# A quiet first stage, a halved last element, and the second layer's first slot filled by a product

## The edit

In stage one the loads of the first two experts' weights are issued one element earlier, the stores that clear the second layer's slots are issued after the sixth element's mix, GpSimd issues its scatter ahead of the next layernorm's work in its loop, VectorE normalises for the gate at the end of the loop's step, and TensorE turns for the gate after the projection and forms the logits one element later. In stage three the last element's 16 heads are carried through copy, transposes and projection in two halves, the first among the remaining heads; its gate takes the raw rows, with the layernorm applied to the logits afterwards (`wless` holds minus the column sums of the gate's weights). At the start of stage four the first slot's rows without the last element's are loaded early and turned and shifted by a product with 0s and 1s; the last element's rows are added in the same PSUM banks by a product with a matrix of 0s and 1s (`into`), made on VectorE from the positions.

```diff
@@ -373,8 +381,9 @@
                 load_ctx(b + 4)
                 if b == 0:
                     empty_slots(0)
-                elif b > 1:
-                    load_expert(0, b - 2, b - 2)
+                elif b < 3:
+                    load_expert(0, b - 1, b - 1)
+            sp.wait_ge(S["o_ps"], 6)
             empty_slots(1)
 
             def load_tokens(k, s, u):
...
@@ -483,7 +492,13 @@
                 if b == 3:
                     sp.wait_ge(S["q_xT"], B)
                     load_second(1, 1, 1)
-            load_slots(1)
+            sp.wait_ge(R[1]["put0"], 16 * (1 + B))
+            sp.wait_ge(R[1]["put1"], 16 * (1 + B - 2))
+            sp.dma_start(xtok[0][0:HALF[1]].rearrange("p g d -> p (g d)"), slots[1][:, 0]).then_inc(S["early_in"], 16)
+            sp.wait_ge(R[1]["put1"], 16 * (1 + B))
+            load_tokens(1, 1, 1)
+            sp.wait_ge(F[1]["xT_ps"], 1)
+            load_tokens(1, 0, 0)
             load_slots_rest(1)
             for u in range(2):
...
@@ -610,10 +627,6 @@
             for b in range(B):
                 if b:
                     rsqrt(1, b - 1)
-                if b + 3 < B:
-                    rsqrt(0, b + 3)
-                if b + 2 < B:
-                    tokens_bias(b + 2)
                 if b == 4:
                     for k in range(2):
                         for u in range(2):
@@ -621,6 +634,10 @@
                     pool.wait_ge(S["emptied0"], 16 * (NE - 2))
                 if b > 3 and b % 2 == 0:
                     scatter_route(b // 2 - 2)
+                if b + 3 < B:
+                    rsqrt(0, b + 3)
+                if b + 2 < B:
+                    tokens_bias(b + 2)
             rsqrt(1, B - 1)
             for r in (2, 3, 4):
                 scatter_route(r)
...
@@ -691,16 +715,20 @@
                     place_hot(b - 1)
                 if early:
                     max_parts(b + 1, 0)
+                if b == 4:
+                    ranks_row()
                 if late:
                     place_weight(b - 1, 1 - u)
                     place_row(b - 1, 1 - u)
                     scatter(b - 1, 1 - u)
                     place_seen(b - 1)
             rsqrt(3, B - 1)
-            place_hot(B - 1)
-            place_weight(B - 1, 1)
-            place_row(B - 1, 1)
-            scatter(B - 1, 1)
+            place_hot(LAST)
+            place_weight(LAST, 1)
+            pool.wait_ge(R[1]["place"], 4 * LAST + 2)
+            pool.wait_ge(R[1]["row2"], B)
+            pool.wait_ge(S["early_in"], 16)
+            scatter(LAST, 1)
...
@@ -866,13 +896,11 @@
                 mix(b)
                 if b + 2 < B:
                     tokens_turn(b + 2)
+                project(b)
                 if b:
                     gate_turn(b - 1)
-                project(b)
-                if b == B - 1:
-                    gate_ranks(2)
-                if b:
-                    gate_logits(b - 1)
+            gate_ranks(2)
+            gate_logits(B - 2)
             pe.wait_ge(S["wk_in"], 16)
             pe.wait_ge(S["s_exp"], B)
             keys(0, 0)
...
@@ -904,6 +932,24 @@
                                   ident[0:m, 0:m])
                 last.then_inc(F[k]["xT_ps"], 1)
 
+            def first_columns():
+
+                n, m = CAPS[1], HALF[1]
+                pe.wait_ge(S["early_in"], 16)
+                pe.wait_ge(S["consts_made"], 6)
+                for c in range(DC):
+                    for g in range(2):
+                        mm(bank[c][:, 0:n], xtok[0][0:m, g, c * P:(c + 1) * P], shift[:, (1 - g) * m:(1 - g) * m + n],
+                           start=(g == 0), stop=False)
+
+            def last_columns():
+
+                n = CAPS[1]
+                pe.wait_ge(S["made"], 4)
+                for c in range(DC):
+                    last = mm(bank[c][:, 0:n], xrow[0][1][:, c * P:(c + 1) * P], into, start=False, stop=True)
+                last.then_inc(F[1]["xT_ps"], 1)
+
             def slot_up(k, s, u, it, results_of=None):
 
                 pe.wait_ge(F[k][f"w1_in{u}"], 16 * (it + 1))
...
@@ -964,8 +1012,7 @@
                         slot_down(0, s, u, s // 2)
                     return
                 slot_up(k, 0, 0, 0)
-                slot_tokens(k, 1, 1, 0)
-                slot_down(k, 0, 0, 0)
+                slot_down(k, 0, 0, 0, lambda: slot_tokens(k, 1, 1, 0))
                 slot_up(k, 1, 1, 0, 0)
                 slot_tokens(k, 2, 0, 1)
                 slot_down(k, 1, 1, 0)
...
@@ -1109,9 +1162,32 @@
                     last = mm(bank[7][0:T, D:2 * D], oT[:, c, :], wT[:, WO, c, :], start=(c == 0), stop=(c == 1))
                 last.then_inc(S["e_y"], 1)
 
+            def half_tokens(o):
+
+                pe.wait_ge(S["h_out"], LAST + o + 1)
+                for q in (2 * o, 2 * o + 1):
+                    last = tr(bank[7][0:T, q * P:(q + 1) * P], outT[:, q, :], ident[:])
+                last.then_inc(S["h_outT"], 1)
+
+            def half_turn(o):
+                pe.wait_ge(S["h_o"], LAST + o + 1)
+                if o:
+                    pe.wait_ge(S["e_oTs"], LAST + o)
+                tr(bank[1][:, o * T:(o + 1) * T], oa[:, o * P:(o + 1) * P], ident[0:T, 0:T]).then_inc(S["e_oT"], 1)
+
+            def half_project(o):
+                pe.wait_ge(S["e_oTs"], LAST + o + 1)
+                last = mm(bank[2][0:T, 0:D], oT[:, o, :], wT[:, WO, o, :], start=(o == 0), stop=(o == 1))
+                if o:
+                    last.then_inc(S["e_y"], 1)
+
             def choice_turn(b, u):
-                pe.wait_ge(LN[3]["xn"], nth(3, b))
...
                         if i == 3:
                             queries(3)
-            keep_clock(2)
-            out_tokens(B - 1, 1)
-            pe.wait_ge(S["h_rinv"], B)
             keep_clock(1, 5)
-            out_turn(B - 1, 1)
+            half_tokens(1)
             keep_clock(2, 5)
-            out_project(B - 1, 1)
-            keep_clock(12, 5)
-            choice_turn(B - 1, 1)
+            half_turn(1)
+            keep_clock(1, 5)
+            half_project(1)
             keep_clock(2, 5)
-            choice_logits(B - 1, 1)
+            choice_turn(LAST, 1)
+            keep_clock(2, 5)
+            choice_logits(LAST, 1)
+            keep_clock(8, 5)
+            choice_ranks(LAST, 1)
+            first_columns()
             keep_clock(10, 5)
-            choice_ranks(B - 1, 1)
-            keep_clock(34, 5)
+            last_columns()
             experts(1)
             slot_results(1, NE - 1, 1)
 
...
@@ -1631,8 +1732,6 @@
                     residual(b - 1)
                 if b + 1 < B:
                     row_max(b + 1)
-                if b:
-                    gate_norm(b - 1)
                 if b > 3 and b % 2 == 0:
                     route_weight(b // 2 - 2)
                     route_place(b // 2 - 2)
@@ -1643,6 +1742,8 @@
                     moments(0, b + 3)
                 if b + 2 < B:
                     tokens_norm(b + 2)
+                if b:
+                    gate_norm(b - 1)
                 if b > 2 and b % 2:
                     route_best(b // 2 - 1)
                     route_hot(b // 2 - 1)
...
@@ -1662,7 +1763,12 @@
 
             def slot_tokens(k, s, u):
                 dve.wait_ge(F[k]["xT_ps"], s + 1)
-                v.tensor_copy(flat(xsT[k][u]), bank[0][:, 0:DC * CAPS[k]]).then_inc(F[k]["xT_sb"], 1)
+                if k and isinstance(s, int) and s == 0:
+                    v.tensor_copy(xsT[1][0][:, 0], bank[0][:, 0:CAPS[1]])
+                    v.tensor_copy(xsT[1][0][:, 1], bank[1][:, 0:CAPS[1]]).then_inc(F[1]["xT_sb"], 1)
+                    dve.wait_ge(F[1]["x_in0"], 16)
+                else:
+                    v.tensor_copy(flat(xsT[k][u]), bank[0][:, 0:DC * CAPS[k]]).then_inc(F[k]["xT_sb"], 1)
                 if not (isinstance(s, int) and s < 2):
...
@@ -1806,6 +1914,35 @@
                 dve.wait_ge(R[1]["g_ps"], b + 1)
                 hop(v.tensor_tensor(logit[:], bank[3][0:T, GATE2:GATE2 + NE], gate_b[:, 1, :], ALU.add))
 
+            def choose_raw():
+
+                dve.wait_ge(R[1]["g_ps"], B)
+                dve.wait_ge(LN[3]["rstd"], nth(3, LAST))
+                dve.wait_ge(R[1]["put1"], (B // 2 - 1) * 32 + 16)
+                link(v.scalar_tensor_tensor(raw[:], wless[:], lmv[3][:, 1, 0:1], bank[3][0:T, GATE2:GATE2 + NE],
+                                            ALU.mult, ALU.add))
+                hop(v.scalar_tensor_tensor(logit[:], raw[:], rstd[3][:, 1:2], gate_b[:, 1], ALU.mult, ALU.add))
+
+            def place_last():
+
+                dve.wait_ge(R[1]["row"], B - 1)
+                hopped(LAST, 7)
+                v.scalar_tensor_tensor(ra[:], topi[:, 0:2], float(CAPS[1]), rs[:], ALU.mult, ALU.add)
+                link(v.tensor_scalar(keep[:], rs[:], float(CAPS[1]), FAR, ALU.is_ge, ALU.mult))
+                v.tensor_tensor(pos[1][:], ra[:], keep[:], ALU.add).then_inc(R[1]["row"], 1)
```

(128 more changed lines are left out.)

2 lines of the change are left out of this document (added).

## What the kernel has to compute

```python
x = x + attention_0(layernorm(x), ctx, ctx, lens)     # one head; masked where both positions reach lens
x = x + experts_0(layernorm(x))                       # 8 experts, the best one for each token, gelu
x = x + attention_1(layernorm(x), ctx)                # 16 heads of 16, own Wq, Wk, Wv, Wo
x = x + experts_1(layernorm(x))                       # 8 experts, the best two for each token:
    logits = t @ gate_w + gate_b;  p, i = top_k(softmax(logits), 2);  p = p / sum(p)
    rank = cumsum of the tokens that chose an expert, in token order
    a token is kept by an expert while rank <= C = int(1.25 * 896 / 8) = 140
    out[token] += p * (relu(t @ w1[e] + b1[e]) @ w2[e] + b2[e])
```

## Where the time went without the edit

| | before |
|---|---|
| median of 3 runs | 424.47 us (424.46 to 427.24) |
| the profiled execution, its time / its span | 423.68 us / 421.9 us |
| TensorE busy | 384.4 us (91%) |
| VectorE, ScalarE, GpSimd busy | 184.3, 178.2, 134.3 us |
| granted TensorE clock, mean over the span | 0.972 |
| granted clock, 46 to 52 us / 52 to 58 us / 58 to 64 us | 0.85 / 0.58 / 1.00 |
| granted clock, 338 to 341 us / 341 to 348 us / 348 to 358 us | 0.88 / 0.56 / 1.00 |
| the DMA engines' busy share, 28 to 34 / 34 to 40 / 40 to 46 / 46 to 52 us | 0.69 / 0.98 / 0.94 / 0.43 |

### Profiler output for the unedited kernel

One profiled execution on the slowest core, in us unless ns is written; L12 is line 12 of the kernel. 1 busy time (PEld: TensorE's weight loads), 2 busy tenths in 40 slices (PEclk: granted clock), 3 DMA queues, 4 the chain that ended last, 5 costly groups with the idle time before them and its releaser, 6 DMA issues.

```text
span 421.9 us, 8787 instructions
## 1 busy us (share of the span) xinstructions
PE 384.4 (91%) x3289; PEld 325.7 (77%) x3289; DVE 184.3 (44%) x594; ACT 178.2 (42%) x487; POOL 134.3 (32%) x310
## 2 busy tenths in 40 slices
PE   6998699999999999968799999999998979999990
PEld 3766565899999998745687788788875669999990
DVE  4357337641122221358886686768652101112100
ACT  1433223633434333334575566656563013344330
POOL 3643434001111111122521544453354402323432
PEclk9999879999999999989999999999999969999996
DMA  7989501556596999344399976796300016898811
GB/s 261 376 293 381 207 22 35 169 203 208 192 262 217 275 255 205 83 109 143 87 319 227 237 169 162 193 245 151 80 16 3 12 41 227 297 277 293 250 20 14
DMA packets 34314, 76.11 MB, mean 180 GB/s; under 512 B 10899, under 2 KB 22429, under 8 KB 30046
## 3 DMA queue, kind: packets, MB, share of 16 engines
q1 hardware_dynamic: 30398, 70.42, 56.1%
q0 software_dynamic: 3712, 4.73, 4.8%
q10 hardware_dynamic: 160, 0.37, 0.3%
HBM read 61.81 MB, written 14.93 MB: 182 GB/s over the span
## 4 chain that ended last, share of the span: by engine, by line
PE 73%; DVE 8%; DMA 6%; POOL 4%; issue 3%; ACT 3%; SPq 1%; POOLq 0%; DVEq 0%; ACTq 0%
PE bank L917 17%; PE bank L927 16%; PE bank L1058 4%; PE bank L1091 4%; PE bank L796 4%; PE bank L1076 4%; PE bank L1079 4%; PE bank L776 3%; PE bank L718 3%; DMA slot_tokens<-xpair,pos 2%; PE bank L817 2%; PE bank L1109 2%; PE bank L945 2%; DVE head_max L1845 2%; PE bank L842 2%
## 5 line engine op out<-in xcount | busy, mean ns | idle before, releaser
L917 PE MATMUL bank<-queries_rest,w 128*128 128x168 f32 (+1 forms) x512 | 74.8, 302 | 0.6 <-DVE queries_rest L1665 0.6
L917 PEld LDWEIGHTS bank<-queries_rest,w 128*128 128x128 f32 x512 | 71.2, 197 | 1.0 <-issue 1.0
L1420 ACT ACTIVATE probsT<-bank 125x336 f32<-125x336 f32 x128 | 56.5, 450 | 34.5 <-PE bank L1079 32.8
L1845 DVE TENSOR_REDUCE head_max<-bank 112x1 f32<-112x375 f32 x128 | 65.9, 540 | 9.2 <-PE bank L1058 8.8
L927 PE MATMUL bank<-query_split,w 128*128 128x168 f32 (+1 forms) x512 | 69.9, 295 | 0.0
L927 PEld LDWEIGHTS bank<-query_split,w 128*128 128x128 f32 x512 | 68.2, 190 | 2.0
L1335 ACT ACTIVATE query_split<-bank,small 128x168 f32<-128x168 f32 (+1 forms) x128 | 42.9, 386 | 41.4 <-PE bank L917 41.0
L1677 DVE TENSOR_SCALAR xpair<-bank,slot_meta 84x256 f32<-84x256 f32 (+1 forms) x32 | 13.9, 475 | 90.7 <-PE bank L945 90.7
L1058 PE MATMUL bank<-key_stack,query_stack 128*112 128x375 bf16 x128 | 42.5, 339 | 3.7 <-DVE head_max L1845 2.5
L1079 PEld LDWEIGHTS bank<-query_stack,key_stack 128*125 128x125 bf16 x384 | 42.1, 137 | 2.7
L530 POOL DMA_INDIRECT expert_rows<-xpair,slot_ids x16 | 15.1, 941 | 84.5 <-DVE xpair L1677 82.1
(11 more groups left out here) (196 smaller groups left out, 556.5 us busy)
## 6 DMA issues: line engine op xcount, KB each, us to landing
w<-in_L_up SPq DMA_DIRECT2D x16, 1024.0 KB, 5.5
w<-in_L_down SPq DMA_DIRECT2D x16, 1024.0 KB, 6.1
key_stack<-key_parts SPq DMA_DIRECT2D x32, 281.2 KB, 5.1
key_parts<-key_split SPq DMA_DIRECT2D x8, 562.5 KB, 8.7
ctx<-in_ctx_rows SPq DMA_DIRECT2D x8, 384.0 KB, 6.2
key_stack<-key_parts SPq DMA_DIRECT2D x16, 187.5 KB, 5.0
query_stack<-query_parts SPq DMA_DIRECT2D x32, 84.0 KB, 4.3
ctxT<-in_ctx_cols SPq DMA_DIRECT2D x1, 1500.0 KB, 15.1
```

The source lines that it names most:

```text
L917: last = mm(bank[1 + q][:, r * CAPS[k]:(r + 1) * CAPS[k]], w1[u][:, c, f * P:(f + 1) * P], xsT[k][u][:, c, :], start=(c == 0), stop=(c == 1))
L1420: nc.scalar.activation(probsT[i % (2 * QUAD)][:], bank[4 + i % 2][0:KP, 0:KT * T], ACT.Exp, scale=1.0 / HD ** 0.5).then_inc(S["h_exp"], 1)
L1845: v.tensor_reduce(hmax[g][:, j:j + 1], bank[score_bank(b * NH + h)][0:T, 0:KL], axis=AX.X, op=ALU.max).then_inc(S["h_max"], 1)
```

## Expected

TensorE sets the pace nearly everywhere, so time is won only where it waits: 6.0 (stage one) + 8.2 (last head's copy to first expert product) + 1.5 (first slot's clock) = 15.7 us, giving 408.8 us, range 403.5 to 414.5.

## Timing with the edit

Change in run time: -3.6%.

| | before | after |
|---|---|---|
| median | 424.47 us (419.06 to 427.24, 4 runs) | 407.41 us (407.10 to 407.64, 4 runs) |
| ratio, with its 95% interval | | 0.964 (0.955 to 0.973) |
| the profiled execution, its time / its span | 423.68 / 421.9 us | 407.64 / 405.9 us |
| mean granted TensorE clock | 0.972 | 0.993 |

The account below looks back on a forecast made before the run.

Parts of the forecast that it names:

- the junction: From the last head's copy through the ranks to the second layer's first expert product: some 8.2 us to be saved.
- Stage one, forecast 6.0 us: Two long steps between row maxima, 17.86 us where 11.28 would do: nearly all of 6.6 us back, less about 0.6.
- one wait: VectorE stands still 3.55 us before the gate's layernorm, as the scatter freeing its buffer has not landed; TensorE then idles.
- the gate's later tail: Cost in stage one of the gate coming later: about 0.6 us off the 6.6 us won back.
- Up to the ranks, forecast 2.4 us: Last head's copy to ranks, 10.1 us: halving saves about 1.5, gate ahead of layernorm about 1.5, added work costs 0.6.
- the added work among the heads: Cost of the last element's early half, done among its remaining heads: 0.6 us.
- Behind the ranks, forecast 5.8 us: Ranks to first expert's first product: early product, ten clock products, last product and copies, about 4 us instead of 9.8.
- The clock of the first slot, forecast 1.5 us: Second layer's first up products, 6.76 us at granted clock 0.56: without idle time ahead, about 1.5 us comes back.
- The other side: Clearing stores delay later scatters and waits inside the last element lower its tail's clock: about 425 us; slower, chance 0.02.

## Review

### Why the prediction was right in the sum, and where its terms were off

**The main cause.** The 16.0 us between the profiled spans are 5.1 us of stage one, 3.0 us of the last element's steps up to its ranks, 5.1 us from the ranks to the second layer's first product, and 2.7 us of that slot's products at full clock (0.1 us lies between). In short, the change takes away two stretches in which TensorE had no useful product: 3.5 us of standing idle in stage one, and at the junction the last element's chain of waits, which clock products (products whose results nobody reads) filled up to a rest of 1.9 us. The slow clock behind each of them went with it. The forecast was 408.8 us and the time 407.41 us. Every gain that it named was there, but each was mis-sized by 0.6 to 1.2 us, two up and two down, so that the sum came out so near is in part luck.

**Stage one, forecast 6.0 us, measured 5.1 us.** The forecast said that one wait, VectorE's 3.55 us for a scatter, was the reason, and that issuing it sooner, emptying the queue and moving the waiting instruction would give nearly all of 6.6 us back, less 0.6 us for the gate's later tail. This is a term that was mis-sized, in three places. Of the two long steps the first takes 6.24 us where 5.64 us was allowed, and it does so without the wait as well: 6.25 us with the queue and the scatter alone changed, 6.30 us in the changed kernel. With that, and a second step of 5.92 us in the new order, the two gave 5.64 us (17.86 to 12.22 us), not 6.6 us. The tail cost nothing: from the last row maximum to the first expert product 22.04 us pass, against 22.24 us before. And the new order, which the forecast named as a help, cost time ahead of the stall: a step between row maxima is 5.93 us in the changed kernel against 5.64 us, so the maximum in front of the long steps came 0.75 us later (40.59 us against 39.84 us). With the queue and the scatter changed and the old order kept, the first expert product came 5.92 us earlier (74.02 us); with the new order as well, 5.07 us. In the new order TensorE turns for the gate right ahead of the next element's transposes and meets the copy of that result in its own stream:

```profile
30.66 1.11 PE bank L870 x4
31.77 0.21 PE bank L746 x2
32.01 0.37 ACT xgT L1275
32.42 0.56 PE bank L771 x4
32.98 1.35 PE bank L845 x4
```

This is the chain of waits of the changed kernel: projection, gate transposes, ScalarE's copy of 0.37 us, gate logits, next scores. From projection to scores it takes 2.32 us. In the kernel before, the same chain has no copy in it and takes 1.59 us; elsewhere in the step the new order wins a part of the 0.73 us back:

```profile
31.02 0.87 PE bank L842 x4
31.89 0.30 PE bank L743 x4
32.19 0.41 PE bank L825 x3
32.61 1.26 PE bank L817 x4
```

The order was the second cure of an ill that the first had healed: with the order alone the scatter landed as late as ever, and 4.07 us came back all the same in the trace, though that kernel's times (median 425.69 us against 424.14 us) don't show a gain; with the queue alone, 5.28 us came back.

**What the loss consisted of.** The forecast read the loss as one wait with a slow stretch behind it, and that was right: with clock products put in the 3.47 us gap of the kernel before, and the wait left at 3.72 us, the clock from 52 to 58 us was 1.00 instead of 0.58 and the first expert product came 2.86 us earlier. That is about half of the 5.92 us that could be won back; the other half, by subtraction, goes to the wait.

**Up to the ranks, forecast 2.4 us, measured 3.0 us.** Carrying the last element's heads in two halves was to give 1.5 us and the gate on raw rows 1.5 us, less 0.6 us for the added work among the heads. From the last copy to the residual 4.07 us became 2.99 us (321.70 to 325.77; 316.50 to 319.49), so halving gave 1.1 us. From there to the reading of the ranks 6.11 us became 4.15 us. In both kernels TensorE can form the ranks when GpSimd has the choice as `hot`, and a line of each timeline shows what follows, first before, then after:

```profile
330.88 0.20 POOL L553 TENSOR_TENSOR hot<-hot 112x8 bf16<-112x8 f32 x1 [3.02 <-DVE hot L1823]
331.63 0.17 PE L1125 MATMUL bank<-hot,tri 112*112 112x8 bf16 x1
```

```profile
322.98 0.30 POOL L568 TENSOR_TENSOR hot<-hot 112x8 bf16<-112x8 f32 x1 [1.40 <-DVE hot L1960]
323.34 0.21 PE L1201 MATMUL bank<-hot,tri 112*112 112x8 bf16 x1 [0.40 <-POOL hot L568]
```

From the residual to the end of `hot` 5.31 us became 3.79 us, so the raw gate gave 1.5 us, as forecast. The other 0.4 us is what the forecast did not have: before, ten clock products held the rank product back for 0.55 us after `hot` was there, and after it TensorE waits for `hot`. The 0.6 us of cost never came: from the last copy of the element before to the last copy 13.72 us pass in both kernels (307.98 to 321.70; 302.78 to 316.50). Halving and raw gate were not taken out one by one; the shares are read from the traces.

**Behind the ranks, forecast 5.8 us, measured 5.1 us.** The forecast left about 4 us for the early rows' product, ten clock products and the last product; 4.63 us remain. They begin with 0.34 us until the early load has landed (323.94 us), behind the scatter of the element before the last, a wait that the forecast did not look for; then come the early product (1.22 us), the clock products (1.89 us), the last product (0.49 us) and 0.7 us for its copies. The clock products are now the longest piece of this chain, and fewer of them were not tried. With the slot's rows taken through HBM again and the rest of the change kept, the kernel took 410.70 us, and 8.97 us passed in place of 4.63 us, so the product itself is worth 4.3 us. Of the other 0.7 us of the 9.70 us before, 0.5 us came from making the positions on VectorE (2.32 to 1.83 us up to the scatter's issue), and 0.2 us from the slot's transposes, which ran in 0.48 us instead of 0.72 us. What the product replaces is two trips: the scatter took 2.08 us to land and the load 2.50 us in that run. The Trainium skill, "DMA: Bandwidth & Descriptors", in "Anatomy of one DMA — SWDGE (gpsimd) path", puts the fixed cost of a transfer that GpSimd issues at about 2.0 us. The scatter is one, and its 2.08 us agree.

**The clock of the first slot, forecast 1.5 us, measured 2.7 us.** The forecast set the 6.76 us of the slot's up products beside the first layer's 4.66 us and allowed 1.5 us. But these products are narrower than the first layer's (140 columns against 168), so at full clock they take 4.05 us, and the whole difference was the clock: with clock products across the gap in the kernel before, they took 4.05 us at 1.00. The Trainium skill, "TensorE: Matmul & The Clock Gate", in "What's actually happening", has it that "the default state is throttled, and activity releases the throttle"; by that rule, products whose results nobody reads would hold the clock as well as any, and the trace agrees in both gaps (1.00 instead of 0.58 and 0.56).

**The other side.** The way named for a time of some 425 us, that the clearing stores delay the later scatters and the clock falls within the last element, did not come about: the clock was 1.00 in every stretch from 40 to 70 us and from 300 to 361 us.

### What to carry to other kernels

Price a stall by what it does to the engine that sets the pace: here 3.5 us of idle TensorE cost 6 us, since the clock fell behind it, and in the traces either an earlier arrival or something else to do meanwhile was enough. When two cures for one stall are at hand, measure each alone, for the second may only cost (0.85 us here, by two traces). Where the last few rows hold up a whole stage, adding them by a product with 0s and 1s into a sum already begun saves a trip through memory (4.3 us here), and then the rows loaded early are the next to wait for.

### What the runs showed of the hardware that was not expected

The clock's fall is not a plain function of the gap. In five traces with the junction as before, TensorE was idle for 1.91, 1.91, 1.81, 1.97 and 2.00 us, then turned the rows, and was idle again for 0.63 us; the second layer's first 32 up products took 6.76, 7.03, 5.72, 5.72 and 5.72 us, so the longest gap is not the one with the longest loss. With 1.44 us and 0.63 us they took 4.05 us, as with a gap of 0.28 us. And one and the same write of expert rows took 2.4 us in four traces and 4.1 to 4.3 us in four others, with kernels of equal instructions on both sides.
